# The base projection's weight halves, interleaved in place or packed into freed places

**Trace summary.** The page is one execution under the profiler, slowest core; times in us unless marked ns, Lnnn a source line. Parts: engine busy times, 40 slices in busy tenths (PEclk is TensorE's granted clock), DMA queues, the critical chain, the costliest instruction groups (busy, mean ns, idle before and its releaser), DMA issues.

```text
span 312.4 us, 6169 instructions; the slowest of 8 cores (310.3 to 312.4 us)
## 1 busy us (share of the span) xinstructions
PE 298.4 (96%) x2169; PEld 173.2 (55%) x2169; DVE 242.7 (78%) x436; ACT 188.4 (60%) x583; POOL 79.7 (26%) x79
## 2 busy tenths in 40 slices
PE   1998899999999999999999999999999999999995
PEld 0358764754754855755756656655454444455542
DVE  4987886899899899899899899747464999656331
ACT  6978554679879989889889889866422000021100
POOL 4799900183222231240200000073030000002130
PEclk9999999999999999999999999999999999999999
DMA  3760799998606606606506400699928980000003
GB/s 81 186 249 4 201 306 355 283 348 260 187 26 201 204 2 202 203 2 208 196 9 224 173 3 1 216 308 355 322 73 296 302 286 2 0 0 2 0 12 124
DMA packets 10367, 50.09 MB, mean 160 GB/s; under 512 B 1536, under 2 KB 2176, under 8 KB 8288
## 3 DMA queue, kind: packets, MB, share of 16 engines
q1 hardware_dynamic: 10080, 49.29, 49.1%
q10 hardware_dynamic: 256, 0.40, 0.5%
HBM read 48.64 MB, written 1.05 MB: 159 GB/s over the span
## 4 chain that ended last, share of the span: by engine, by line
PE 87%; DVE 6%; DMA 2%; ACT 2%; issue 1%; ACTq 0%; DVEq 0%
PE bank L1169 18%; PE bank L817 13%; PE bank L818 12%; PE bank L819 12%; PE bank L276 3%; PE bank L302 3%; PE bank L930 3%; PE bank L913 3%; PE bank L1206 2%; PE bank L1205 2%; PE bank L1204 2%; PE bank L869 2%; PE bank L867 2%; DMA base_parts<-in_outer 2%; PE bank L911 2%
## 5 line engine op out<-in xcount | busy, mean ns | idle before, releaser
L817 PE MATMUL bank<-group,x_high 128*128 128x256 bf16 (+1 forms) x256 | 83.9, 328 | 0.6 <-DVE x_low L580 0.6
L818 PE MATMUL bank<-group,x_high 128*128 128x256 f16 (+1 forms) x256 | 83.7, 327 | 0.0
L819 PE MATMUL bank<-group,x_low 128*128 128x256 bf16 (+1 forms) x256 | 83.7, 327 | 0.0
L677 DVE TENSOR_TENSOR group<-group 128x1536 f16<-128x1536 f32 x24 | 42.6, 1775 | 0.0
L731 POOL TENSOR_TENSOR base_parts<-base_parts 128x512 f16<-128x512 f32 x16 | 22.6, 1436 | 59.4 <-DVE work L1091 59.4
L817 PEld LDWEIGHTS bank<-group,x_high 128*128 128x128 f16 x256 | 24.9, 97 | 21.2 <-issue 7.8
L683 ACT ACTIVATE group<-group 128x1536 bf16<-128x1536 bf16 x24 | 35.3, 1495 | 0.0
L819 PEld LDWEIGHTS bank<-group,x_low 128*128 128x128 f16 x256 | 24.9, 97 | 17.2
L1169 PE MATMUL bank<-group,oT 128*128 128x512 bf16 (+1 forms) x144 | 33.3, 387 | 0.0
L818 PEld LDWEIGHTS bank<-group,x_high 128*128 128x128 f16 x256 | 24.9, 97 | 13.7
L731 POOL TENSOR_TENSOR group<-group 128x512 f16<-128x512 f32 x12 | 12.1, 1043 | 67.7 <-DMA group<-in_wo 52.3
(11 more groups left out here) (198 smaller groups left out, 581.8 us busy)
## 6 DMA issues: line engine op xcount, KB each, us to landing
group<-in_wqkv SPq DMA_DIRECT2D x32, 768.0 KB, 6.5
group<-in_wo SPq DMA_DIRECT2D x9, 1024.0 KB, 12.8
base_parts<-in_wo SPq DMA_DIRECT2D x7, 1024.0 KB, 25.9
group<-in_base SPq DMA_DIRECT2D x8, 512.0 KB, 6.7
out_rows<-h_rows SPq DMA_DIRECT2D x4, 256.0 KB, 2.1
ag<-in_ag SPq DMA_DIRECT2D x1, 544.0 KB, 23.2
bias<-in_base_b SPq DMA_DIRECT2D x1, 512.0 KB, 21.7
lb<-in_lb SPq DMA_DIRECT2D x1, 512.0 KB, 24.1
```

The costliest lines, as they stand in the source:

```text
L677: nc.vector.tensor_tensor(packed(g, i)[1], words, halves(words)[0], ALU.subtract).then_inc(w_ready, 1)
L817: mm(out, xh[:, c, tok], wv[0], start=(c == first), stop=False, skip_group_check=True)
L818: mm(out, xh[:, c, tok], wv[1], start=False, stop=False, skip_group_check=True)
L819: last = mm(out, xl[:, c, tok], wv[0], start=False, stop=(c == KC - 1), skip_group_check=True)
```

**Old kernel.**

| what | before |
|---|---|
| time, median of 3 (lowest to highest) | 314.49 us (314.38 to 315.08) |
| profiled execution: its time, its span | 314.14 us, 312.4 us |
| spans of the 8 cores | 310.3 to 312.4 us |
| granted TensorE clock of the cores | 0.998 to 1.0 |
| busy: PE, DVE, ACT, POOL | 298.4, 242.7, 188.4, 79.7 us |
| chain that ended last: PE's share | 87% |
| in place low half of a base chunk (L661), all forms, mean | 1608 ns |
| packed low half of 1536 words (L677, DVE), mean | 1775 ns |
| packed high half of 1536 words (L683, ACT), mean | 1495 ns |

**Reference program.**

```python
h = tok(A_abslog, A_phase, x, 1024)                    # (32, 64, 1024) token features
h = h + attn(layernorm(h), Wq, Wk, Wv, Wo)             # linear + sliding window attention, then @ Wo
h = h + ffn(layernorm(h), gate_w, base_w, base_b, lora_A, lora_B)

def ffn(x, ...):
    gate_logits = einsum('bsd,ed->bse', x, gate_w)
    weights, selected = top_k(gate_logits, 2)          # then softmax over the two
    result = einsum('bsd,od->bso', x, base_w) + base_b # the base projection, 1024 x 1024
    low = einsum('bsd,erd->ebsr', x, lora_A)
    lora_out = einsum('ebsr,eor,bse->bso', low, lora_B, w_full)
    return result + 2.0 * lora_out
```

**Modification.** The base projection's chunks are still loaded where they were. The low half of chunk c is now written contiguously into the first or second half of another place (those of Wo blocks 8 to 11), and ScalarE copies the high half beside it. Both wait until the chunk has landed and until the Wo block whose place they write is used up. TensorE waits for both kinds of pieces and reads contiguous halves.

```diff
+BASE_PACKED = [WO_EARLY + KC // 2 + c // 2 for c in range(KC)]
...
-    homes = [thirds[WO_THIRDS[c // per]][:, (c % per) * HID:(c % per + 1) * HID] for c in range(KC)]
-    m.BT = [[halves(words)[i] for words in homes] for i in range(2)]
+    places = [thirds[WO_THIRDS[c // per]][:, (c % per) * HID:(c % per + 1) * HID] for c in range(2 * KC)]
+    homes, packs = places[:KC], places[KC:]
+    m.BT = [[words[:, 0:HID // 2].bitcast(BF16) for words in packs], [words[:, HID // 2:HID].bitcast(F16) for words in packs]]
+    base_high = sem("base_high")
...
     def base_split(eng):
         eng.wait_ge(base_ready, KC)
+        eng.wait_ge(base_high, KC)
...
+    def base_landed(eng, c):
+        eng.wait_ge(base_in[c], 16)
+        eng.wait_ge(m.wo_used, BASE_PACKED[c] + 1)
+
     def low_base(dve, c):
-        low(dve, nc.vector, ("base", c), base_ready)
+        base_landed(dve, c)
+        nc.vector.tensor_tensor(m.BT[1][c], homes[c], halves(homes[c])[0], ALU.subtract).then_inc(base_ready, 1)
+
+    def high_base(act, c):
+        base_landed(act, c)
+        nc.scalar.activation(m.BT[0][c], halves(homes[c])[0], ACT.Copy).then_inc(base_high, 1)
...
             att["scalar"](act, between)
+            for c in range(KC):
+                wts["high_base"](act, c)
             out["root"](act, 0)
```

More of the change, by code:

```diff
@@ L683, in high_copy @@
         nc.scalar.activation(packed(g, i)[0], halves(words)[0], ACT.Copy).then_inc(w_high, 1)
+    def base_landed(eng, c):
+        eng.wait_ge(base_in[c], 16)
+        eng.wait_ge(m.wo_used, BASE_PACKED[c] + 1)
     def low_base(dve, c):
-        low(dve, nc.vector, ("base", c), base_ready)
+        base_landed(dve, c)
[3 more added lines that the diff above has]
+        nc.scalar.activation(m.BT[0][c], halves(homes[c])[0], ACT.Copy).then_inc(base_high, 1)
     m.weights_split, m.aux_split, m.base_split, m.weight = split, aux_split, base_split, weight
-    return dict(load=load, high_copy=high_copy, low_later=low_later, low_pool=low_pool, low_aux=low_aux, low_base=low_base)
+    return dict(load=load, high_copy=high_copy, low_later=low_later, low_pool=low_pool, low_aux=low_aux, low_base=low_base, high_base=high_base)
 def wo_weights_stage(nc, io, m):
```

**Predicted.** TensorE was taken to bound the kernel where the change acts: 96 base matmuls x 0.010 us = 0.97 us, with side work off the path, so 314.49 - 0.97 = 313.5 us, range 313.0 to 314.3 us.

**After the run.** About level: a run takes 0.35% less time than it did.

| what | before | after |
|---|---|---|
| median of 21 runs each, in one comparison | 314.9 us | 313.98 us |
| ratio, with 95% interval | | 0.9965 (0.9955 to 0.9976) |
| profiled execution: its time, its span | 314.14 us, 312.4 us | 313.99 us, 312.2 us |
| from the first base matmul to the end of the last LoRA matmul | 26.96 us | 25.99 us |

The changed kernel is faster by 0.35% (0.24 to 0.45%), which is 1.1 us of 314.9 us. The two medians themselves lie 0.92 us apart, a ratio of 0.9971; one of the 21 runs of the kernel before fell into a slower state at 359.76 us, and the ratio in the table leaves it out. The median of 314.9 us is that of the kernel before in the same comparison; the 314.49 us of its first three runs is a little lower.

The account below looks back on a forecast made before the run.

Parts of the forecast that it names:

- The pace, taken from another stage: Base projection: packed halves should advance 0.216 us per matmul, as in the attention stage, instead of 0.226 us.
- All of it on the path: Base projection: all 96 matmuls set the end, so 0.010 us off each gives 0.97 us.
- The side work stays hidden: VectorE and ScalarE before the residual: added work stays off the path, VectorE's pieces ending by 268.6 us, before 272.27 us.
- VectorE's packed low halves: VectorE before the residual: 1024 packed words take about 1.2 us each, no more than now; eight took 10.11 us before.
- The wait for the last Wo block: Ahead of the final two pieces: Wo blocks 8 to 11 used up near 265.0 us, 32 matmuls before the residual.
- ScalarE's copies: ScalarE's idle stretch of 32.98 us ending at 275.03 us: eight copies, at most 1.495 us each, two left after 265.0 us.
- The path to slower: Shared reads end VectorE's pieces 5 us later, the residual starts 2 us late, kernel 315.3 us; chance of slower 0.06.
- a wait of 1 us: First transposes, on the slower path: they wait about 1 us beyond what slack hides after the residual starts 2 us late.

**Why the prediction was right.**

The main cause: TensorE takes 0.216 us per matmul where it reads 512 columns of contiguous 16-bit halves and 0.226 us where every second 16-bit word is skipped, and all 96 matmuls of the base projection lie on the path to the end. With that read pattern changed alone, on the same bytes in the same places and with VectorE and ScalarE as before, the kernel took 313.56 us against 314.61 us, a ratio of 0.9966 (0.9956 to 0.9976); the full change has 0.9965 (0.9955 to 0.9976).

- **The pace, taken from another stage.** The forecast took the pace of packed halves from the attention stage of the kernel before, which runs the same three products, and the pace of interleaved ones from the base projection. The changed kernel's base matmuls advance by 0.216 us, as taken over. The Trainium skill, in "TensorE: Matmul & The Clock Gate", section "Wait — 56ns, not 53.3ns?", puts back-to-back matmuls of 512 columns at 215.7 ns at full clock; the packed rows of this case agree with 0.216 us, the interleaved ones stand 0.010 us above it.
- **All of it on the path.** The forecast was 96 x 0.010 = 0.97 us. The stretch from the first base matmul to the end of the last LoRA matmul fell from 26.96 to 25.99 us, by 0.97 us, and no new wait opened in it. With every base product run three times, the kernels took 357.73 us in place and 354.86 us packed, 2.87 us apart, about three times the gain.
- **The side work stays hidden.** The forecast had VectorE's packed low halves at about 1.2 us each and ended by 268.6 us; all eight took 9.35 us, 1.17 us each, and ended at 268.55 us. That this meets the 268.6 us is chance: that figure was a bound, with the last two pieces at 1.775 us each from 265.0 us. The wait for the last Wo block, put near 265.0 us, let ScalarE go at 265.84 us in a trace whose TensorE ran 0.8 us late, and at 264.93 us in the run with the side work alone. ScalarE's copies were bounded by 1.495 us each and measured 1.05 us. With all side work and waits of the change but the old interleaved read, the kernel took 314.23 us against 314.61 us, ratio 0.9991 (0.9981 to 1.0001), and the base stretch stayed at 26.96 us. Whether the side work gives some 0.3 us elsewhere is open, as the interval reaches zero.
- **The path to slower did not open.** VectorE and ScalarE reading the same words together was the way to 315.3 us. VectorE had more idle time ahead of the residual than before, 4.53 us against 2.98 us, of which 0.8 us is the later start of the residual. The 315.3 us doesn't follow from the steps that the forecast gave for this path: a wait of 1 us on top of 313.5 us makes 314.5 us.
- **The absolute time is 0.5 us above the forecast** of 313.5 us (313.98 us), because it started from a median of 314.49 us and the kernel before had 314.9 us in the comparison. As a difference, 0.97 us was forecast and 1.1 us (0.24 to 0.45% of 314.9 us, 0.8 to 1.4 us) measured.

The profiled spans alone, 312.4 us before and 312.2 us after, would have shown almost nothing of this. The profiled execution of the changed kernel reached the base projection 0.81 us later. Of this 0.66 us came among 112 matmuls with Wo, which took 25.96 us instead of 25.30 us; the granted clock fell there to 0.83 between 255 and 260 us. That is where ScalarE's new copies run, so the change itself might be suspected. But cores 4 to 7 had the same copies at a clock of 1.00. The run with the packed read alone, with a granted clock of 0.999 to 1.0 on all cores, reached it at 282.24 us, and the one with the side work at 282.00 us, at a clock of 0.998 to 1.0, so the change's work ahead of it doesn't delay it by itself. What lowered the clock in that one execution is open.

**What to carry to other kernels.**

When TensorE runs without a gap, compare the distance between neighbours in the chain for the same shape in different stages: 0.226 against 0.216 us told the whole gain here, while the matmuls' busy times overlap and sum to nothing that ends the kernel. Packing 16-bit halves contiguously is worth about 0.010 us per matmul of 512 columns, so it pays only where those matmuls set the end and where the engines that pack have idle time and a free place; here that was 96 matmuls, a third of a per cent. The Wo matmuls of this kernel still read their halves in place, and the 112 of them in one run took 25.30 us in the kernel before, 0.226 us each. That packing would take 0.010 us off each of these too is an estimate from the two paces, and no run tests it. Judge a gain of this size by the stretch that the change touches and by many interleaved runs, not by two spans.

**What the runs showed of the hardware.**

- Skipping every second 16-bit word in the moving operand cost 0.010 us of 0.216 us, 4.6%, whether the first or the second of each pair was read: neighbours in the interleaved chain of L1204 to L1206 are evenly 0.22 to 0.23 us apart. The Trainium skill, in "SBUF — State Buffer", section "Door 1: The DMA port swizzle (why `[64,N]` ≈ `[32,N]`)", gives up to 8 bf16 elements as the stride that costs nothing, as a 16-byte line has to be hit at least twice for full bandwidth. A stride of 2 was not free for these matmuls: on the same bytes, with only the pattern changed, the stretch of 96 went from 26.96 us to 26.00 us, and the measurement decides.
- At full clock (1.00 granted) the price shrinks with the columns. The attention stage of the kernel before has 256-column matmuls of both kinds (start us, us, operation; interleaved, from the timeline of TensorE):

```profile
56.72 0.28 PE L817 MATMUL bank<-group,x_high 128*128 128x256 bf16 x1
...
58.65 0.27 PE L819 MATMUL bank<-group,x_low 128*128 128x256 bf16 x1
```

and packed, from its chain:

```profile
80.36 0.11 PE bank L817
...
82.22 0.11 PE bank L819
```

  Each pair spans 17 steps: 1.93 us, 0.1135 us each, and 1.86 us, 0.1094 us each. The difference is 0.004 us at 256 columns, from one stretch of each kind, and 0.010 us at 512.
- At a granted clock of 0.81 the price may be gone. The first weight groups lie in place, and the chain of the changed kernel runs through their 512-column matmuls while the granted clock is 0.81:

```profile
49.46 0.26 PE bank L830
...
55.50 0.26 PE bank L832
```

  These are 23 steps of 0.263 us, where interleaved halves took 0.226 us at full clock. If contiguous halves slowed down in step with the clock, they would take 0.216 / 0.81 = 0.267 us, no less than the interleaved ones. That is an estimate; no run here shows contiguous halves of 512 columns at 0.81, so how much packing gains at that clock is open.
- A granted clock of 0.81 came and went within the profiled execution of the changed kernel, while TensorE stayed busy (8.00 of 8 us from 46 to 54 us, 24.00 of 24 us up to 78 us). On cores 0 to 3 it fell again between 255 and 260 us, and not on cores 4 to 7. In the four experiments the profiled executions had 0.998 to 1.0 on every core. The Trainium skill, in "TensorE: Matmul & The Clock Gate", section "Seeing it yourself", describes a limiter that takes a whole die to 13/16 of the clock; the 0.81 in the windows is that level, and no run here shows what brought it on.
